# Attention scores issued one slot sooner, and two expert products moved into the end of an attention

### Which function is being tuned?

```python
x = x + L0_xattn(layernorm(x), ctx)          # no weights
x = x + L0_ffn(layernorm(x), ...)            # ternary weights
x = x + L1_xattn(layernorm(x), ctx, ...)     # softmax(q k / sqrt(8)) v, projected
x = x + L1_ffn(layernorm(x), ...)            # 8 experts, top 2, capacity 256, gelu
x = x + L2_xattn(layernorm(x), ctx, ...)     # attention over the top 32 keys
x = x + L2_ffn(layernorm(x), ...)            # the experts choose their tokens
x = x + L3_xattn(layernorm(x), ctx, ...)     # as L1, with a temperature
x = x + L3_ffn(layernorm(x), ...)            # 8 experts, all computed
```

### Which lines change?

In `attention`, from the second batch on, slot g issues the scores of group g + 2 instead of g + 1; slot 3 issues the first scores of the next batch and, behind the query projection and ahead of the output's turn, its second scores too. The products of experts 0 and 1 of the first batch of `moe1` are issued in slot 1 of the last turn of `attn1`, into two other PSUM banks, instead of after `attn1`. The wait for the residual of `attn1` moves behind them, `values(2)` on VectorE moves behind `route_gates(0)`, and one `turn_input` moves ahead of an outer product.

```diff
+        def inner_bank(b, e):
+            return (PT_BANK[0], O_BANK)[e] if (b, e) in ((0, 0), (0, 1)) else H2_BANK[e % 2]
...
+            def inner(mo, b, e):
+                pe.wait_ge(s["hT"], of(mo, "hT", b, e + 1 - 2))
+                for c in range(NC):
+                    ins = pe.matmul(inner_bank(b, e)[:, P * c:P * (c + 1)], w1[:, e, P * c:P * (c + 1)],
+                                    m_xnT[:, b, :], start=True, stop=True)
+                ins.then_inc(s["h_ps"], 1)
...
                     for g in range(NG):
-                        if g < NG - 1 and has(0):
+                        if b == 0 and g < NG - 1:
                             scores(ph, b, p, g + 1)
+                        if b > 0 and has(0) and g < NG - 2:
+                            scores(ph, b, p, g + 2)
                         if g == NG - 1 and has(1):
                             scores(ph, b + 1, 1 - p, 0)
...
                         if g == 3 and has(2):
                             project_queries(ph, b + 2, p)
+                        if g == NG - 1 and has(1):
+                            scores(ph, b + 1, 1 - p, 1)
                         if g == 3 and has(-1):
                             turn_back(b - 1)
...
                                 project_values(2, bank[0:2])
                                 route_logits(0)
+                            if (b, g) == (B + 1, 1):
+                                pe.wait_ge(ld_moe1, 32 * E)
+                                inner("moe1", 0, 0)
+                                inner("moe1", 0, 1)
                             if (b, g) == (B + 1, 2):
                                 route_count(0)
...
+                        if (b, g) == (1 - LEAD, 2):
+                            pe.wait_ge(s["x"], of("attn1", "x", B - 1))
-                        if has(kp):
-                            inner(bp, 2 * pair)
+                        if has(kp) and (bp, pair) != (0, 0):
+                            inner(mo, bp, 2 * pair)
...
+                        if (b, g) == (-1, 2):
+                            turn_input(0, 0)
                         if has(kq):
                             outer(bq, 2 * last + 1)
-                        if (b, g) == (-1, 2):
-                            turn_input(0, 0)
-                        if has(kp):
-                            inner(bp, 2 * pair + 1)
+                        if has(kp) and (bp, pair) != (0, 0):
+                            inner(mo, bp, 2 * pair + 1)
...
-                pe.wait_ge(ld_moe1, 32 * E)
-                pe.wait_ge(ld_small, SMALL)
-                pe.wait_ge(s["x"], of("attn1", "x", B - 1))
                 straight(step, LEAD, 1, first=1 - LEAD)
...
-                    act.activation(hT[:, e % 2, :, :].rearrange("p c k -> p (c k)"), H2_BANK[e % 2][:, :],
+                    act.activation(hT[:, e % 2, :, :].rearrange("p c k -> p (c k)"), inner_bank(b, e)[:, :],
                                    ACT.Gelu_apprx_tanh).then_inc(s["hT"], 1)
...
-                            if (b, g) == (B + 1, 1):
-                                dve.wait_ge(s["vc"], of(ph, "vc", B - 1))
-                                values(2, bank[0:2])
...
                     route_gates(0)
+                    dve.wait_ge(s["vc"], of(ph, "vc", B - 1))
+                    values(2, bank[0:2])
```

More of the change, by code:

```diff
@@ L1068, in experts_and_attention @@
                 layer = LAYER[at]
[L1070 to L1076, removed]
                 def scores(b, p, g):
```

### Where does the old version spend its time?

One profiled execution on the slowest core, in us unless ns is written; L12 is line 12 of the kernel. 1 busy time (PEld: TensorE's weight loads), 2 busy tenths in 40 slices (PEclk: granted clock), 3 DMA queues, 4 the chain that ended last, 5 costly groups with the idle time before them and its releaser, 6 DMA issues. The chain is left out here.

```text
span 760.1 us, 16002 instructions
## 1 busy us (share of the span) xinstructions
PE 603.1 (79%) x5147; PEld 491.1 (65%) x5150; DVE 590.9 (78%) x2639; ACT 507.3 (67%) x1102; POOL 289.7 (38%) x367
## 2 busy tenths in 40 slices
PE   6689877799798677777777653635987998999998
PEld 5466533566598566666666532434975667999998
DVE  8989899699716999999999999777458994333332
ACT  7467645588546788787878732111849887877785
POOL 6644111434025777777767674220024430000000
PEclk9689989799989999999999955556999999999999
DMA  4232455722300000000000110000060000000000
GB/s 139 36 47 10 111 182 135 186 42 35 55 2 1 2 1 2 1 2 2 1 1 2 48 55 11 0 0 1 2 223 1 1 2 1 5 5 8 6 5 8
DMA packets 37153, 26.19 MB, mean 34 GB/s; under 512 B 11286, under 2 KB 30798, under 8 KB 37071
## 3 DMA queue, kind: packets, MB, share of 16 engines
q1 hardware_dynamic: 37071, 25.18, 13.9%
HBM read 19.92 MB, written 3.67 MB: 31 GB/s over the span
## 5 line engine op out<-in xcount | busy, mean ns | idle before, releaser
L2188 DVE MATCH_REPLACE8 sb_shared<-sb_v,sb_shared 128x128 f32<-128x128 f32 x512 | 135.8, 279 | 0.0
L579 POOL TENSOR_TENSOR sb_rstd<-sb_ve,sb_minus_half 128x1 f32<-128x1 f32 x48 | 26.9, 562 | 264.4 <-DVE sb_ve L1876 202.1
L2182 DVE MAX8 sb_v<-sb_shared 128x8 f32<-128x128 f32 x512 | 110.8, 281 | 0.2 <-ACT sb_shared L1628 0.2
L1103 PE MATMUL bank<-sb_w,sb_hT 128*128 128x128 f32 x512 | 69.8, 279 | 33.2 <-ACT sb_id_rep L1637 33.2
L1733 ACT ACTIVATE sb_k_part<-bank,sb_b_col 128x128 f32<-128x128 f32 x256 | 70.8, 389 | 26.6 <-PE bank L1257 26.4
L1103 PEld LDWEIGHTS bank<-sb_w,sb_hT 128*128 128x128 f32 x512 | 63.1, 193 | 37.6 <-ACT sb_hT L1606 37.1
L2300 DVE SCALAR_TENSOR_TENSOR sb_x_res<-bank,sb_gates,sb_x_res 128x128 f32<-128x128 f32 x64 | 22.5, 351 | 72.1 <-PE bank L1265 72.1
L1074 PE MATMUL bank<-sb_ctx_tok,sb_w 128*128 128x128 f32 x512 | 70.6, 282 | 1.4 <-DVE sb_x_res L2088 1.4
L2051 DVE TENSOR_TENSOR sb_p_sb<-bank,sb_mx 128x512 f32<-128x512 f32 x96 | 65.8, 685 | 5.4 <-DVE sb_mx L2043 0.5
L1257 PE MATMUL bank<-sb_xnT,sb_w 128*128 128x128 f32 x512 | 68.9, 278 | 0.0
L2043 DVE TENSOR_REDUCE sb_mx<-bank 128x4 f32<-128x512 f32 x96 | 65.3, 680 | 3.6 <-PE bank L853 3.3
(11 more groups left out here) (335 smaller groups left out, 1396.5 us busy)
## 6 DMA issues: line engine op xcount, KB each, us to landing
sb_w<-in_L_ffn_w SPq DMA_DIRECT2D x16, 256.0 KB, 4.9
sb_k_st<-key_parts SPq DMA_DIRECT2D x64, 64.0 KB
sb_w<-in_L_ffn_W SPq DMA_DIRECT2D x16, 256.0 KB, 4.4
key_parts<-sb_k_part SPq DMA_DIRECT2D x6, 512.0 KB, 7.4
sb_k_part<-key_parts SPq DMA_DIRECT2D x4, 512.0 KB, 8.0
sb_k_st<-sb_k_part SPq DMA_DIRECT2D x48, 32.0 KB
sb_w<-in_L_ffn_W_down SPq DMA_DIRECT2D x2, 456.0 KB
sb_w<-in_L_ffn_W_up SPq DMA_DIRECT2D x1, 682.0 KB
```

What stands on the lines that cost most here:

```text
L1103: ins = pe.matmul(Y_BANK[1][:, 0:D], hT[:, e % 2, c, :], w2[:, e, c, :], start=(c == 0), stop=(c == NC - 1))
L2182: found[j] = own.mark(dve.max(v8[:, r, j, rnd, :], src[:, r, j, :]))
L2188: ins = dve.match_replace(sel[:, r, j, :], v8[:, r, j, rnd, :], src[:, r, j, :], TAKEN)
```

### What were the times without the change?

| | |
|---|---|
| median of three runs | 762.78 us |
| profiled execution | 761.86 us, span 760.1 us |
| TensorE busy | 603.1 us (79%) |
| VectorE busy | 590.9 us (78%) |
| ScalarE busy | 507.3 us (67%) |
| mean granted clock of TensorE | 0.91 |
| 160 to 200 us (`attn1`): PE, DVE, ACT busy | 37.64, 37.50, 33.91 of 40 us |
| 200 to 240 us (end of `attn1`, first experts) | 35.86, 15.18, 18.83 of 40 us, clock 0.91 |
| 600 to 640 us (`attn3`) | 37.28, 32.76, 33.10 of 40 us |

### What was expected?

The prediction took VectorE to set the pace in the plain attentions, with the other engines close behind. Its sum was 762.8 - 1.0 (three attentions) - 2.5 (experts' products) = 759.3 us, range 756.5 to 763.0.

### Faster or slower?

The kernel now needs 0.95% more time.

The changed kernel takes 770.65 us (median of five runs, 768.76 to 771.92) against 762.78 us: a ratio of 1.0095, 95% interval 1.0075 to 1.0115. It is 7.9 us slower; the forecast was 759.3 us, in a range up to 763.0 us.

What follows compares the result with a forecast made beforehand.

Steps and rivals of the forecast that it cites:

- TensorE's 12.3 us of waiting for the shift ahead of its scores is its own slack, and not on the path: Plain attentions: TensorE waits 12.3 us for the shift before its scores; claimed to be slack, off the path.
- A net gain of 1.0 us from the three attentions: Three plain attentions: scores issued sooner, less what the output's later turn costs, claimed to save 1.0 us net.
- a small prize: Plain attentions: all 96 maxima together waited only 3.3 us for scores, so earlier issue can give back little.
- The second scores ahead of the output's turn: Next batch's second scores (523 ns) delay the output's turn; part of the half microsecond expected to show in the first attention.
- The named way to a slower time: Attentions: TensorE waits one shift later, output's turn slips 0.5 us in some 18 batches; 9 us lost, about 768; chance 0.10.
- The experts' products in the pause, 2.5 us: End of second attention: two experts' products moved into the first pause, first outer product 3.4 us earlier, 2.5 us kept.
- The clock was to drop on the outer products: After the second attention: TensorE's low clock meets the outer products instead of the experts' products, giving back 0.9 us.

### Why was the prediction wrong?

The main cause is a wait in TensorE's queue. The change lets TensorE issue the fourth scores of a batch in slot 1, where their PSUM bank comes free only with the shift of that same slot. VectorE does not need these scores yet (it takes their maximum 2.3 us after they start); the transposes and products that stand behind them in the queue are needed sooner. With this early issue alone (third and fourth scores sooner, nothing else) the kernel took 773.81 us against 763.15; with all of the scores' part and without the experts' part 773.05; with the experts' part alone (two experts' products in the pause, the bias on the values later) 761.17. So the parts add up: +9.9 and -2.0 us, and the whole change measures 770.65 - 762.78 = +7.9 us.

- **"TensorE's 12.3 us of waiting for the shift ahead of its scores is its own slack, and not on the path": this step failed.** The wait was read as a total over the kernel and not by what stands behind it. After the change it is 24.4 us, and some 0.55 us of it falls in slot 1 of every middle batch of the second attention. The turn of the next input then comes 3.37 us after the start of that slot's shift instead of 2.64; ScalarE's copies, the output's turn and VectorE's reciprocal follow without a gap, and the next shift starts 7.53 us after the last, where a batch took 7.22 us. Before, this loop was open: TensorE reached the scores after the shift had ended, and VectorE came to the reciprocal 0.47 us after the turn was done. The links of the loop are read from the timeline; that the early issue is what costs the time is shown by the run that has it alone.
- The transposes that waited behind the scores had had their input for long: in the changed kernel's timeline the exponential ended at 168.33 and they started at 170.49, behind the scores of 170.15. The Trainium skill, "TensorE: Matmul & The Clock Gate", section "Step-by-step: what each phase is for", says that matmuls stay in program order and only weight loads are pulled ahead; the trace agrees.
- **A net gain of 1.0 us from the three attentions: wrong in sign.** VectorE's wait for scores, 3.3 us in the kernel before, was a small prize, as said, and it grew to 5.7 us. The attentions lost 9.9 us. In the trace of the scores' part alone (single executions, 10.3 us in all) it is 0.3 us in each middle batch and more in a few, which makes 6.0 us between the first and last maxima, and 4.3 us behind the last ones, where TensorE has more left to do.
- **The second scores ahead of the output's turn** were held to be what the change costs. Alone they cost nothing that can be measured (763.45 against 763.15 us).
- **The named way to a slower time was the right one, with a chance of only 0.10.** It had TensorE waiting for one shift later before it turns the weights, and the output's turn slipping behind that: 9 us lost, about 768 us. That its 9 us lie so near the 9.9 measured is in part luck: the forecast took 0.5 us in some 18 batches, a middle batch lost 0.3 us, and 4.3 us came behind the last maxima of the three attentions, which the forecast did not have.
- **The experts' products in the pause, 2.5 us: 2.0 us measured, with two errors that nearly cancel.** The clock was to drop on the outer products and take 0.9 us; it did not drop at all (1.00 granted from 200 to 240 us), and alone this part brings the first outer product 3.6 us closer to the last maximum. But moving the bias on the values out of the residual's way put its 1.67 us on VectorE ahead of the router's statistics, on which GpSimd waits before it adds a bias that the experts' outputs need; TensorE stood 1.42 us for it. With that bias moved behind the statistics too, the experts' part alone took 759.14 us, 3.2 us under the kernel before.

### What carries over to other kernels?

Before you issue something sooner on an engine that works in order, ask which wait it takes along and who needs the work behind it. A small total of idle time bounds what the move can give, but not what it can cost: follow the instructions behind the wait around to the same wait one turn later, and compare that sum with the present period. The same goes for work that is moved out of one wait: look at who waits for what now comes after it.

### What did the runs show of the hardware?

**The clock of TensorE.** Stretches of the kernel before and then of the changed one around the pause (length, busy us of PE, PEld, DVE, ACT, POOL, granted clock, DMA):

```profile
204.00:206.00 2.00, 0.77 (x7) 0.58 (x6) 1.28 (x14) 0.38 (x2) 0.00 (x0) 1.00 0.56 73
206.00:208.00 2.00, 0.90 (x6) 0.61 (x6) 1.93 (x13) 1.28 (x1) 0.00 (x0) 0.59 0.59 77
208.00:210.00 2.00, 1.03 (x5) 1.06 (x6) 1.83 (x10) 0.00 (x0) 0.00 (x0) 0.50 0.25 39
```

```profile
212.00:214.00 2.00, 2.00 (x20) 2.00 (x20) 1.33 (x15) 0.23 (x1) 0.00 (x0) 1.00 0.00 0
214.00:216.00 2.00, 1.31 (x12) 0.79 (x10) 1.01 (x6) 1.38 (x2) 0.00 (x0) 1.00 0.00 0
216.00:218.00 2.00, 1.17 (x10) 1.18 (x11) 1.86 (x12) 1.25 (x3) 0.00 (x0) 1.00 0.00 0
```

Before, TensorE was busy for 0.77 and 0.90 us of two stretches of 2 us, and the clock that was granted then fell to 0.50, the lower of its two levels (1.2 GHz), under the products that start at 208.97 and take 3.75 us. With the products in the pause it was busy throughout the first stretch shown, and the clock stayed at 1.00 (2.4 GHz) up to 240 us, although TensorE stood still for 1.42 us twice behind them.

**GpSimd holds VectorE's scaling.** VectorE scales the next input in 0.34 us where GpSimd does nothing, and in the second attention (`attn1`) it took 1.31 us (the changed kernel's timeline):

```profile
104.90 0.34 DVE L1892 TENSOR_SCALAR sb_xn<-sb_x_res,sb_mv,sb_rstd 128x128 f32<-128x128 f32 x1
...
170.56 1.28 POOL L609 TENSOR_TENSOR sb_q_st<-sb_qb,sb_q_st 64x512 fp32r<-64x512 f32 x1
...
170.61 1.31 DVE L1892 TENSOR_SCALAR sb_xn<-sb_x_res,sb_mv,sb_rstd 128x128 f32<-128x128 f32 x1
```

It ended 0.08 us after GpSimd's operation, and within 0.1 us of its end in every batch of `attn1` and `attn3` where the two met, before and after the change. The Trainium skill, "GPSIMD Engine Reference", section "1. Specifications", says that GpSimd's SBUF interfaces are shared with VectorE, with contention for VectorE's instructions in a two-port mode or with two SBUF inputs. Which mode the scaling runs in, no row here names; the rows agree in that it is held while GpSimd works, to the end of the operation. The hold is there in both kernels: in the middle batches of `attn1` the scaling took 1.17 us before and 1.31 us after.
